# Scores of a masked softmax from float32r halves, two heads to TensorE's rows

### What is the reference?

```python
def _L1_attn_ref(hidden_states, w_attn, b_attn, w_proj, b_proj):
    qkv = hidden_states @ w_attn + b_attn
    q, k, v = jnp.split(qkv, 3, axis=-1)          # then split into 16 heads of 16
    scores = jnp.einsum('bhqd,bhkd->bhqk', q, k) / jnp.sqrt(jnp.float32(HD))
    scores = jnp.where(causal[None, None, :, :], scores, neg)
    attn = jax.nn.softmax(scores, axis=-1)
    ctx = jnp.einsum('bhqk,bhkd->bhqd', attn, v)
    return ctx.reshape(b, s, d) @ w_proj + b_proj

x = x + _L0_attn_ref(...)                          # linear attention
x = x + _L0_xattn_ref(...)
x = x + _L0_ffn_ref(...)                           # spline layer
x = x + _L1_attn_ref(_layernorm(x, axis=-1), ...)  # masked softmax: the change
x = x + _L1_xattn_ref(...)
x = x + _L1_ffn_ref(...)                           # mixture of experts
```

### What was edited?

q and k are split into two float32r parts (a rounded upper half and the rest) instead of three bfloat16 parts, and three products instead of six stand below each other, so that a head takes 48 rows (50 with the maximum). Two heads lie in rows 0 to 63 and 64 to 127 of one stack. Score units alternate between the two halves of the rows; the narrow units of the maxima pass hold two heads, and one reduction takes the maxima of both, so that a group has 40 units instead of 48. The mask of a diagonal block is added by two matmuls of 64 rows instead of one of 128. Each unit takes two steps of the order, the score in one and the mask in the other. The stores of the parts go as four transfers per tile, and the loads of the stacks and of the maxima are issued by GpSimd's queue instead of SyncE's. One table of constants is loaded later.

```diff
+Q_HALVES = (0, 0, 1)
+K_HALVES = (0, 1, 0)
+PAIR = 2
+HALF = P // PAIR
+KHALVES = 3 * HD
+SHIFTED = P + HALF
+BLOCKS = HPG * 12
+
+
+def maxima_units():
+
+    units = []
+    for t in range(TILES):
+        for half in range(t // TPS + 1):
+            cols = min(t + 1 - half * TPS, TPS) * P
+            for heads in ([(0, 1)] if PAIR * cols <= SPAN else [(0,), (1,)]):
+                units += [(t, half, cols, array, heads) for array in (1, 0)]
+    return units
+
+
+MAXIMA = maxima_units()
...
@@ -523,13 +565,14 @@
                     maxima = e["maxima"](n)
                 if n:
                     weighted = e["weighted"](n - 1)
-                for _ in range(MAXIMA_LEAD):
-                    next(maxima or side, None)
+                for _ in range(2 * MAXIMA_LEAD if maxima else 0):
+                    next(maxima)
                 while maxima or weighted:
-                    if weighted and next(weighted, "end") == "end":
-                        weighted = None
-                    if maxima and next(maxima, "end") == "end":
-                        maxima = None
+                    for _ in range(2):
+                        if weighted and next(weighted, "end") == "end":
+                            weighted = None
+                        if maxima and next(maxima, "end") == "end":
+                            maxima = None
                     if step % 3:
                         next(side, None)
                     step += 1
...
@@ -834,28 +877,33 @@
                     done.then_inc(*u.fills(pair))
                     yield
 
+            def mask_diagonal(block, table, array, heads):
+                rows = slice(array * HALF, (array + 1) * HALF)
+                for part in (slice(HALF, SHIFTED), slice(0, P)):
+                    done = pe.matmul(block, shift_bf[rows, part], table[rows, part].unsqueeze(1).to_broadcast([HALF, heads, P]), start=False,
+                                     stop=True, skip_group_check=True)
+                return done
+
             def maxima(n):
                 b, g = GROUP_ORDER[n]
                 u, slot = u_max[b, g], slot_of["d", b, g]
-                stack = stacks[slot]
+                stack = pair_stacks[slot]
                 if n == 0:
-                    pe.wait_ge(masks_cast, 3)
-                pe.wait_ge(stack_landed[slot].sem, 16 * STACK_DMAS * loads_by["d", b, g])
-                k = 0
-                for j in range(HPG):
-                    for t in range(TILES):
-                        for half in range(t // TPS + 1):
-                            cols = min(t + 1 - half * TPS, TPS) * P
-                            diagonal = half == t // TPS
-                            pe.wait_ge(*u.vacant(k))
-                            done = pe.matmul(u.bank(k)[:, 0:cols], stack["q"][0:KSTACK, j, t * P:(t + 1) * P],
-                                             stack["k"][0:KSTACK, j, half * SPAN:half * SPAN + cols], start=True, stop=True, skip_group_check=True)
-                            if diagonal:
-                                done = pe.matmul(u.bank(k)[:, cols - P:cols], ident_bf[:, :], mask_qk_bf[:, :], start=False, stop=True,
-                                                 skip_group_check=True)
-                            done.then_inc(*u.fills(k))
-                            k += 1
-                            yield
+                    pe.wait_ge(masks_cast, MASKS_CAST)
+                pe.wait_ge(pair_landed[slot].sem, 16 * dmas_by["d", b, g])
+                for k, (t, half, cols, array, heads) in enumerate(MAXIMA):
+                    rows = slice(array * HALF, array * HALF + KHALVES)
+                    pe.wait_ge(*u.vacant(k))
+                    for i, j in enumerate(heads):
+                        done = pe.matmul(u.bank(k)[:, i * cols:(i + 1) * cols], stack["q"][rows, j, t * P:(t + 1) * P],
+                                         stack["k"][rows, j, half * SPAN:half * SPAN + cols], start=i == 0, stop=True, skip_group_check=True)
+                    yield
+                    if half == t // TPS:
+                        blocks = u.bank(k)[:, 0:len(heads) * cols].rearrange("p (i n) -> p i n", i=len(heads))
+                        done = mask_diagonal(blocks[:, :, cols - P:cols], mask_qk_bf, array, len(heads))
+                    done.then_inc(*u.fills(k))
+                    yield
+                k = len(MAXIMA)
                 yield from pause(2)
                 pe.wait_ge(maxima_done, n + 1)
                 pe.wait_ge(*u.vacant(k))
@@ -865,7 +913,7 @@
             def weighted(n):
                 b, g = GROUP_ORDER[n]
                 u, slot = u_scores["d", b, g], slot_of["d", b, g]
-                stack, k = stacks[slot], 0
+                stack, k = pair_stacks[slot], 0
                 probs = [HT[b][:, c, s * SPAN:(s + 1) * SPAN] for c in range(DC) for s in range(SPANS)]
                 blocks_before = 12 * n
 
@@ -882,25 +930,25 @@
                                          start=kb == 0, stop=last, skip_group_check=True)
                     done.then_inc(weighted_done, 1)
 
-                if n == 0:
-                    pe.wait_ge(rows_set, 3)
                 if g == 0:
                     for pair in range(TILES // 2):
                         pe.wait_ge(*u_v[b].empty(pair))
                     pe.wait_ge(ones_set[b], 2)
-                pe.wait_ge(maxima_landed[n % 2].sem, 32 * (n // 2 + 1))
+                pe.wait_ge(maxima_landed[n % 2].sem, 64 * (n // 2 + 1))
                 block = 0
                 for c in range(SPANS):
                     held = None
                     for kb in range((c + 1) * TPS):
                         off = max(0, kb * P - c * SPAN)
                         for j in range(HPG):
-                            cols, diagonal = SPAN - off, kb * P >= c * SPAN
+                            cols, diagonal, array = SPAN - off, kb * P >= c * SPAN, j % PAIR
+                            rows = slice(array * HALF, array * HALF + KHALVES + 2)
                             pe.wait_ge(*u.vacant(k))
-                            done = pe.matmul(u.bank(k)[:, 0:cols], stack["k"][0:KSTACK + 2, j, kb * P:(kb + 1) * P],
-                                             stack["q"][0:KSTACK + 2, j, c * SPAN + off:(c + 1) * SPAN], start=True, stop=True, skip_group_check=True)
+                            done = pe.matmul(u.bank(k)[:, 0:cols], stack["k"][rows, j // PAIR, kb * P:(kb + 1) * P],
+                                             stack["q"][rows, j // PAIR, c * SPAN + off:(c + 1) * SPAN], start=True, stop=True, skip_group_check=True)
+                            yield
                             if diagonal:
-                                done = pe.matmul(u.bank(k)[:, 0:P], ident_bf[:, :], mask_kq_bf[:, :], start=False, stop=True, skip_group_check=True)
+                                done = mask_diagonal(u.bank(k)[:, 0:P].unsqueeze(1), mask_kq_bf, array, 1)
                             done.then_inc(*u.fills(k))
                             k += 1
                             if j < HPG - 1:
...
                 for k in range(2 * DC * SPANS):
                     yield
-                    f, _, both, _ = softmax_sets[b][k % 2]
+                    f, upper = softmax_sets[b][k % 2]
                     act.wait_ge(*u.empty(k))
                     if k >= 2:
-                        act.wait_ge(split_stored[b][k % 2].sem, 128 + 32 * (k // 2))
-                    split(b, 8 + k, (None, f, both, None), f)
+                        act.wait_ge(split_stored[b][k % 2].sem, 128 + 64 * (k // 2))
+                    act.copy(upper, f).then_inc(hi_done[b], 1)
                     yield
                 yield from pause(TILES // 2)
 
             def maxima(n):
...
@@ -1690,15 +1734,14 @@
                 for k in range(2 * DC * SPANS):
                     yield
                     w, m = k // DC % 2, k % DC
-                    f, _, both, _ = softmax_sets[b][k % 2]
+                    f, _ = softmax_sets[b][k % 2]
                     dve.wait_ge(*u.full(k))
                     if k >= 2:
-                        dve.wait_ge(lo_done[b], 8 + k - 1)
+                        dve.wait_ge(split_stored[b][k % 2].sem, 128 + 64 * (k // 2))
                     elif b:
-                        dve.wait_ge(lo_done[0], 16)
+                        dve.wait_ge(split_stored[0][k].sem, 384)
                     dve.tensor_scalar(f, u.bank(k), bias_col[:, 12 + 2 * w + m:13 + 2 * w + m], 1.0 if w else 0.25, ALU.add,
                                       ALU.mult).then_inc(*u.empties(k))
-                    rest_of(b, 8 + k, f, f, both)
                     yield
                 u = u_v[b]
                 dve.wait_ge(*landed["row2"].all())
@@ -1713,15 +1756,13 @@
 
             def maxima(n):
                 b, g = GROUP_ORDER[n]
-                u, mx, k = u_max[b, g], mxt[n % 2], 0
-                for j in range(HPG):
-                    for t in range(TILES):
```

(113 more changed lines are left out.)

105 lines of the change are left out of this document (45 added, 60 removed).

### What did one profiled run look like?

The page is one execution under the profiler, slowest core; times in us unless marked ns, Lnnn a source line. Parts: engine busy times, 40 slices in busy tenths (PEclk is TensorE's granted clock), DMA queues, the critical chain, the costliest instruction groups (busy, mean ns, idle before and its releaser), DMA issues.

```text
span 1398.6 us, 19420 instructions
## 1 busy us (share of the span) xinstructions
PE 1126.1 (81%) x6344; PEld 668.4 (48%) x6344; DVE 848.4 (61%) x2300; ACT 570.8 (41%) x1158; POOL 393.4 (28%) x420
## 2 busy tenths in 40 slices
PE   4558977995857996687989988998998779897994
PEld 2224654564533563233443443333556337786873
DVE  3676644756574857748666666652865743642476
ACT  2332116712235662244545643566543332442431
POOL 3311003410072412002300020000332580377772
PEclk9888977997778997568999999999999779999997
DMA  6244644763002430203142303001500121264665
GB/s 192 68 86 95 91 57 145 228 121 46 1 1 87 83 46 0 46 1 47 53 84 47 46 1 46 1 2 46 147 1 1 43 82 38 78 190 142 191 216 189
DMA packets 63201, 107.89 MB, mean 77 GB/s; under 512 B 13433, under 2 KB 35291, under 8 KB 62816
## 3 DMA queue, kind: packets, MB, share of 16 engines
q1 hardware_dynamic: 55104, 76.61, 24.9%
q0 software_dynamic: 7680, 17.07, 3.3%
q10 hardware_dynamic: 320, 12.98, 2.9%
HBM read 74.75 MB, written 48.89 MB: 88 GB/s over the span
## 4 chain that ended last, share of the span: by engine, by line
PE 52%; DVE 24%; POOL 7%; ACT 7%; issue 6%; DMA 2%; SPq 0%; DVEq 0%; ACTq 0%; POOLq 0%
PE psum L881 5%; PE psum L851 5%; PE psum L669 5%; PE psum L900 5%; PE psum L1003 4%; POOL rows_by_slot L2056 4%; DVE mx L1722 3%; PE psum L751 3%; PE psum L762 2%; PE psum L776 2%; PE psum L570 2%; DVE stats L1337 2%; PE psum L1022 2%; PE psum L651 2%; DVE X L1904 1%
## 5 line engine op out<-in xcount | busy, mean ns | idle before, releaser
L1722 DVE TENSOR_REDUCE mx<-psum 128x1 f32<-128x512 f32 (+3 forms) x384 | 200.5, 553 | 87.6 <-PE psum L854 57.9
L1247 ACT ACTIVATE work<-psum 128x512 f32<-128x512 f32 (+1 forms) x192 | 95.3, 526 | 93.7 <-PE psum L903 80.1
L1998 POOL TENSOR_TENSOR work<-work,small 128x308 f32<-128x308 f32 x128 | 89.9, 706 | 152.2 <-DVE small L1518 151.8
L851 PE MATMUL psum<-stack_area 96*128 96x512 bf16 (+3 forms) x288 | 105.5, 374 | 31.9 <-DVE mx L1722 27.6
L1929 POOL TENSOR_SCALAR rstd<-mv 128x4 f32<-128x4 f32 (+1 forms) x26 | 6.1, 236 | 403.6 <-DVE mv L1341 308.0
L900 PE MATMUL psum<-stack_area 98*128 98x512 bf16 (+3 forms) x288 | 105.0, 371 | 18.1 <-ACT work L1247 13.2
L751 PE MATMUL psum<-area 128*128 128x308 f32 x256 | 103.5, 491 | 10.0 <-DVE work L1515 5.6
L1247 ACT ACTIVATE HT<-psum 128x384 f32<-128x384 f32 (+2 forms) x192 | 82.6, 455 | 50.9 <-PE psum L903 33.5
L762 PE MATMUL psum<-const_tile,work 128*77 128x128 f32 x512 | 85.9, 297 | 21.0 <-POOL work L1998 12.6
L1003 PE MATMUL psum<-area,work 128*128 x384 | 92.8, 385 | 6.8 <-ACT work L1278 6.8
L1502 DVE TENSOR_REDUCE small<-psum 128x4 f32<-128x308 f32 x128 | 59.2, 462 | 63.4 <-PE psum L754 45.2
(11 more groups left out here) (265 smaller groups left out, 2480.5 us busy)
## 6 DMA issues: line engine op xcount, KB each, us to landing
rows_by_slot<-in_unused_rows ACTq DMA_DIRECT2D x2, 6336.0 KB, 32.4
W<-rows_by_slot SPq DMA_DIRECT2D x48, 264.0 KB
stack_area<-parts_a0q SPq DMA_DIRECT2D x24, 128.0 KB, 4.3
stack_area<-parts_a0k SPq DMA_DIRECT2D x24, 128.0 KB, 7.0
stack_area<-parts_a1q SPq DMA_DIRECT2D x24, 128.0 KB, 4.6
stack_area<-parts_a1k SPq DMA_DIRECT2D x24, 128.0 KB, 7.4
H<-outs_by_token SPq DMA_DIRECT2D x6, 512.0 KB, 4.1
area<-outs_by_token SPq DMA_DIRECT2D x6, 512.0 KB, 5.8
```

The lines of the kernel that those rows point to most:

```text
L851: done = pe.matmul(u.bank(k)[:, 0:cols], stack["q"][0:KSTACK, j, t * P:(t + 1) * P], stack["k"][0:KSTACK, j, half * SPAN:half * SPAN + col ...
L1247: act.activation(p[:, 0:cols], u.bank(k)[:, 0:cols], ACT.Exp).then_inc(*u.empties(k))
L1722: dve.tensor_reduce(mx[:, j, t, half:half + 1], u.bank(k)[:, 0:cols], AX.X, ALU.max).then_inc(*u.empties(k))
L1998: pool.tensor_tensor(ex3, ex3, small[:, of_i + 4:of_i + 8].unsqueeze(2).to_broadcast([P, HPG, CTX]), ALU.mult).then_inc(ctx_prob, 1)
```

### What were the times without the change?

| | before |
|---|---|
| median of 3 runs | 1392.9 us (1385.44 to 1398.92) |
| the profiled execution | 1399.87 us, span 1398.6 us |
| mean granted TensorE clock | 0.881 |
| busy: PE, PEld, DVE, ACT, POOL | 1126.1, 668.4, 848.4, 570.8, 393.4 us |
| first maxima score, last weighted score | 505.5 us, 968.2 us |
| chain that ended last | PE 52%, DVE 24%, POOL 7%, ACT 7%, issue 6% |

### Did it help?

New time over old: 1.159, so slower.

| | before | after |
|---|---|---|
| median, us (runs) | 1393.5 (10) | 1614.6 (10) |
| ratio of after to before | | 1.159, 95% interval 1.154 to 1.164 |
| profiled execution, its span | 1399.87, 1398.6 | 1609.16, 1607.8 |
| mean granted TensorE clock | 0.881 | 0.767 |
| first score of the maxima pass starts | 505.5 | 544.2 |

A forecast was written before the change was run, and what follows sets the result against it. TensorE was taken to bound the softmax stage. Pairing would save it some 60 us, doubled masks might cost 20, fewer maxima save at most 10; counting 35 us as showing, it forecast 1357 us, range 1315 to 1410.

The forecast's parts named there:

- the shadow of a group: GpSimd's queue, masked softmax: stack loads hidden behind a group of some 52 us; a few us more latency for the maxima.
- a float32r score might take twice the time: Scores on TensorE: a condition for the slower outcome, if float32r takes twice bfloat16's time and the halves fail to pair.
- The saving by pairing: Softmax scores on TensorE: halves running together save about 39 us in 280, some 60 over the 463 us stage; 35 show.
- The forecast's base: 512-column scores on the stack area, in the stretch shown: 39.0 and 39.2 us, of 78.2 us up to half lost.
- The doubled masks: Diagonal masks on TensorE: each becomes two, which at best also pair up; another 20 us may go there.
- The 64 maxima saved: VectorE in the softmax: 320 maxima instead of 384 over the same columns, worth 10 us at most.
- The forecast's other side: Softmax stage: float32r twice as slow with pairing failed, or clock at 0.65, adds some 40 us, to 1433; slower 0.21.
- TensorE set the pace: Interleaved maxima and weighted sums, 505 to 968 us: TensorE the limit, busy 32.23 of 35 us at clock 0.95.

### Why was the prediction wrong?

The kernel was forecast at 1357 us, faster, and took 1614.6 us, a ratio of 1.159. The measured loss has one largest cause and a second of nearly its size, each shown by its undoing.

The main cause is the stores of the projected q and k, which go through DRAM on their way to the layout of the scores. In the kernel after each store has two packets in flight and mostly holds its queue for 2.4 us, and VectorE waits 102.9 us for the buffers that they read, in two stretches of 75 us that took about 30 before. With each store split into two of 32 rows, and nothing else changed, the waits fell to 21.1 us and the kernel from 1614.6 to 1527.5 us (ratio 1.159 to 1.099). This is the step that failed most: the prediction followed the change's transfers only as far as GpSimd's queue, where the loads went, and took them to lie in the shadow of a group. It gave the stores no term at all, though the diff shows three things that matter: four stores per tile where there were two, an outermost dimension of two in their destination, and a wait of VectorE for a store's landing where it had waited for GpSimd's subtraction. VectorE and TensorE execute in the fixed order of the program, so a stalled side stage stops the maxima and scores behind it: VectorE was busy for 9.1 of the 75 us of the second stretch.

The second cause is float32r. With the scores in bfloat16 in the same layout, stores split, the kernel took 1451.0 us instead of 1527.5; with each score contracting the rows of two heads at once, 112 rows instead of 48, it took 1459.9 us in bfloat16 instead of 1557.0 in float32r. The prediction feared that a float32r score might take twice the time, and judged it by its columns. The columns cost the same or nearly so; the weight load in front of each score takes about 0.19 us instead of 0.10 at full clock, and where it isn't done before the score begins, one score of 112 rows follows another after 0.34 us instead of 0.23. The sum of the prediction had no term for weight loads.

The saving by pairing, a score of one half of the rows beside a score of the other, was put at 60 us for TensorE, of which 35 should show. No run priced it. The mechanism is there: scores in the two halves start as little as 4 ns apart. But the forecast let every score find a partner, which would be 384 pairs, and in the kernel after 135 of the 768 scores start within 20 ns of the score ahead of them. With the order of the halves turned, the kernel with split stores was 47 us slower (1574.8 against 1527.5), yet 125 scores still started together in place of 138; that 47 lies near the forecast is luck as far as these runs show. The forecast's base was also short: the 39.0 and 39.2 us of 512-wide scores leave out 72 more of them in the same stretch, on the second stack buffer, with 29.5 us.

The doubled masks, feared at 20 us, show no cost of their own: without any mask the bfloat16 layout took 1441.3 us instead of 1451.0, and the kernel before 1384.5 instead of 1391.5, both at a lower granted clock. The 64 maxima saved, put at 10 us at most, brought 3.8 us of VectorE's busy time (200.5 to 196.7).

The forecast's other side had the clock falling to 0.65 and 40 us lost by it. The clock did fall, to 0.59 in the stretch behind the projections, but its price was not isolated. With every weighted score computed twice it rose from 0.58 to 0.74 and the time stayed (1522.6 against 1527.5), although two of the late head groups became 7 and 12 us shorter as their clock rose to 0.83. With 112 rows, and the pairing gone with them, it rose from 0.58 to 0.75 for 18 us, and with the masks left out it fell from 0.77 to 0.60 and the time stayed. In the prediction TensorE set the pace because it was busy 92% of a stretch. That share was no measure of its need: the kernel with split stores was busy 92% too (332.85 of 361 us), and 384 more matmuls could be added to it at no cost in time, at a higher clock. Of the kernel before, 512 mask matmuls, an estimated 30 us at the 60 ns from one start to the next, could be left out for a gain of 7 us.

What stays open is the rest, 57 to 62 us between the bfloat16 layout with split stores and the kernel before. Leaving the masks out of both does not shrink it. The waits of some 21 us for stores that the split left over don't explain it, since they lie ahead of the fourth maxima pass, which the layout ended 7 us earlier than the kernel before; the loss lies behind it. In the last weighted pass, which runs alone, the layout takes about 53 us against 32; with 112 rows, at full clock, 11 us are left of the difference. The lower clock with 48 rows, a score and the release of its bank one step of the order further apart, and changes between half-height and full-height matmuls were not told apart.

### What carries over to other kernels?

Read each transfer of a change by the outermost dimension of both its sides and by who waits for its landing; here a DMA share of 0.13, with the queue held for 2.4 us by a store, meant two of 16 engines at work. Before putting matmuls into another type, price the weight load and what it can hide behind, not only the columns. A busy share near 90% doesn't show that an engine has no time to spare: adding work to it tests that, if the granted clock is read with it. When an edit is meant to take an effect away, count in its trace whether the effect is gone.

### What did the runs show of the hardware?

- At half clock a 512-wide float32r score whose weights were loaded before it began is followed by the next after 427 ns (median), a bfloat16 one after 426 at the least. Weight loads of 128 columns take 182 to 192 ns at full clock in float32r, against 91 to 100 in bfloat16.
- Matmuls in the two halves of the rows start as little as 3 to 4 ns apart, in float32r as well as in bfloat16.
- Scores of 112 rows, none of which ran beside another, went with a higher granted clock in the late stretch than scores of 48 rows, of which some did (0.58 to 0.75 in float32r, 0.77 to 0.90 in bfloat16). More matmuls went with a higher clock too (0.58 to 0.74), and fewer with a lower one (0.77 to 0.60). The whole time moved in none of these by more than 1.2%.
- With bfloat16 scores of 112 rows, the step from a 512-wide score to a 64-row mask takes 314 ns at full clock, against 219 to 227 from a 96-row score to a 128-row mask in the kernel before, and about 220 from a 48-row score to a 64-row mask that does not run beside it: changing between full-height and half-height matmuls costs some 90 ns.
